# Evicting the first half of the weighted values ahead of the last squares, in a pipelined attention pass with a mixture-of-experts block behind it

## The chip, the cores and the metric

The kernel runs on one core of a Trainium2 chip. The metric is the device time of one execution in microseconds (us), the median of several runs. TensorE (PE) multiplies and transposes into PSUM; ScalarE (ACT) and VectorE (DVE) read PSUM and write SBUF; GpSimd (POOL) works in SBUF; SyncE (SP) issues the transfers. The engines run side by side, each through its own instructions in order, and wait for each other by semaphores.

## The reference, cut to what matters

The change lies in the attention half. In short form:

```python
q = (layernorm(x) @ Wq + bq)        # 16 heads of 128
k = (ctx @ Wk + bk); v = (ctx @ Wv + bv)   # 4 heads of 128
q = rmsnorm(q, qn_w); k = rmsnorm(k, kn_w)
probs = softmax(q @ k.T / sqrt(128) + mask)
x1 = x + tanh(g_xattn) * ((probs @ v) @ Wo)
x2 = layernorm(x1)                  # input of the router and of the experts
router, shared_gate = x2 @ gate_w.T, x2 @ shared_gate_w.T
```

There are 64 sequences of 64 tokens, 256 channels. After it comes the feed-forward half (a shared gated MLP and 8 experts, two for each token), which the change leaves alone.

## The kernel before

`attention_pass` takes the 4096 tokens in 32 tiles of 128 (two sequences each). All products of fp32 values are made as three products of high and low parts: ACT copies a PSUM bank to a rounded high part, DVE subtracts it from the bank for the low part, and PE multiplies high by high, high by low and low by high (`three_products`, lines 62 to 64).

`turns(step)` runs `step(k, p, t)` for t = 0 to 33, in a loop of two steps from t = 2 to 29 and written out before and after it. A step is a software pipeline: it projects tile t, does the softmax, the weighted values and the output product of tile t-1, the second layernorm and the router logits of tile t-2, and prepares x of tiles t+1 and t+2. The order on each engine is the order of the calls, and `has(t, ahead)` says whether tile t+ahead exists.

The PE order of a step, as far as it matters: `project(t, 0..5)` with `turn_probs` between; `weighted_values(u=0)` (line 749, into `work` banks 0 and 1; the last matmul of each bank raises `pv_done[0]` and `pv_done[1]`); `turn_tile` of x for tile t+1; the router logits (line 822, into `yb[:, 0:9]`, raising `lg_done`); `weighted_values(u=1)` (banks 2 and 3); `turn_qk(t, 0)`; `output_heads(t-1, 0)` (into `yb[:, 0:256]`), then `turn_qk(t, 1)`, `output_heads(t-1, 1)` and so on; the scores. The head of `output_heads` has two waits:

```python
if g == 0:
    wait_for(pe, lg_taken, t)
pe.wait_ge(o_split, t * 4 + (2 * (g // 2) + 2))
```

Here t is the tile that `output_heads` is called with, t-1 in step t. `lg_taken` is raised by ACT's eviction of the logits (line 459) once in each step from t = 2 on, so step t waits for the eviction of that same step. `o_split` is raised by DVE's low parts of the weighted values (line 648).

The ACT order of the same stretch: `squares(t, 3)`, `probs_high(t, 1)` (line 408), `squares(t, 4)` (line 399: four squares with a sum along the row, for the norm of the last four heads of q; POOL reads the sums in `rms_norm(t, 4)`, line 341), then a loop over u = 0, 1: for u = 1 first `x_highs(t+1)` (line 392) and the logits; for both the two evictions of `ot_h` (line 465, each waits for `pv_done[b]` and for `y_done`). Then `kt_h`, `v_own`, `qt_h` (line 489).

The DVE order: the low parts of the probabilities (line 626, u = 0 and 1), `x_statistics` of tile t+2 (lines 509 to 513), then for u = 0, 1: for u = 1 first `x_lows(t+1)` (line 523); for both the two low parts `ot_l` (line 648). Then `kt_l` and `q_low`.

Of the kernel before, what the change touches and what calls it, by code (L numbers as in the profile page):

```python
# [53 lines left out]
def wait_for(eng, sem, value):  # L54

    if not isinstance(value, int) or value > 0:
        eng.wait_ge(sem, value)
# [9 lines left out]
def attention_pass(nc, ins, kept, scratch):  # L67
# [10 lines left out]
    with ExitStack() as es:  # L78
# [130 lines left out]
        def at(k, p, ahead):  # L209

            q = p + ahead
            return k + q // 2, q % 2
# [13 lines left out]
        def has(t, ahead):  # L226

            return not isinstance(t, int) or 0 <= t + ahead < T
# [152 lines left out]
        @block.scalar  # L381
        def _(act):
            def split_high(n):
                s, count = raw_ready[n]
                view, high, low, _ = pieces[n]
                act.wait_ge(raw_in[s], count)
                act.activation(high, view(stage[s]), ACT.Copy).then_inc(raw_h, 1)

            def x_highs(t):
                act.wait_ge(x_turned, t + 1)  # L390
                wait_for(act, proj_done, t * 6)
                act.activation(xc_h[:, :, :, :], turn_x, ACT.Copy).then_inc(x_high, 1)

            def squares(t, j):
                act.wait_ge(proj_taken, t * 6 + (j + 1))
                wait_for(act, ms_ready, t * 5 + (j + 1) - 5)
                for h in range(4):
                    col = (QF if j == 0 else (j - 1) * BANK) + h * HD
                    ins_ = act.activation(sq_junk[:, col:col + HD], qk[:, col:col + HD], ACT.Square,  # L399
                                          scale=1.0 / QK_GAIN,  # L400
                                          accum_out=sumsq[:, 4 * j + h:4 * j + h + 1])
                ins_.then_inc(squared, 1)

            def probs_high(t, u):
                act.wait_ge(p_turned, t * 2 + (u - 1))
                for b in range(2):
                    wait_for(act, pv_done[b], t * 2 - 2)
                act.activation(pt_h[:, u, :, :], turn[:, 1 - u, :].rearrange("p (i n) -> p i n", i=GQ),
                               ACT.Copy).then_inc(p_high, 1)

            def exponents(t, u):
                heads = slice(u * Q8, u * Q8 + Q8)
                act.wait_ge(shifted, t * 2 + (u + 1))
                act.activation(probs[:, heads, :], probs[:, heads, :], ACT.Exp).then_inc(expd, 1)  # L414

            turn_x = turn[:, 1, :].rearrange("p (s k n) -> p s k n", s=2, k=KC)
            split_high(0)
            x_highs(0)
            for n in range(1, WO_FIRST):
                split_high(n)  # L420

            def step(k, p, t):
                if has(t, -1):
                    exponents(t - 1, 0)
                if has(t, 0):
                    squares(t, 0)
                if has(t, -1):
                    exponents(t - 1, 1)
                if has(t, 0):
                    squares(t, 1)  # L430
                if has(t, -2):
                    pk, _ = at(k, p, -2)
                    act.wait_ge(x2_turned, t - 1)
                    wait_for(act, lg_done, t - 2)
                    turned = yb[:, C:2 * C].rearrange("p (k n) -> p k n", k=KC)
                    act.activation(x2t[:, :, :], turned, ACT.Copy).then_inc(x2_copied, 1)
                    wait_for(act, x2_out[p], pk * 32)
                    act.activation(x2_h[:, p, :, :], turned, ACT.Copy).then_inc(x2_high, 1)
                if has(t, 0):
                    squares(t, 2)  # L440
                if has(t, -1):
                    probs_high(t, 0)
                if has(t, 0):
                    squares(t, 3)
                if has(t, -1):
                    probs_high(t, 1)
                if has(t, 0):
                    squares(t, 4)
                if isinstance(t, int) and t == 0:
                    act.wait_ge(gate_turned, 1)  # L450
                    act.activation(gate_t[:, :, :], yb[:, 0:KC * (NE + 1)].rearrange("p (k n) -> p k n", k=KC),
                                   ACT.Copy).then_inc(gate_split, 1)
                    act.activation(tanh_g[:, :], kept["gates"][:, :], ACT.Tanh).then_inc(gates_done, 1)
                for u in range(2):
                    if u == 1 and has(t, 1):
                        x_highs(t + 1)
                    if u == 1 and has(t, -2):
                        act.wait_ge(lg_done, t - 1)
                        act.activation(logits[:, bass.ds(t - 2, 1), :], yb[:, 0:NE + 1].unsqueeze(1), ACT.Copy  # L459
                                       ).then_inc(lg_taken, 1)  # L460
                    if has(t, -1):
                        for b in range(2):
                            act.wait_ge(pv_done[b], t * 2 + (u - 1))
                            wait_for(act, y_done, t - 1)
                            act.activation(ot_h[:, u * Q8:u * Q8 + Q8, b * SEQ:b * SEQ + SEQ],
                                           work[:, 2 * u + b, :].rearrange("p (i n) -> p i n", i=Q8),
                                           ACT.Copy).then_inc(o_high, 1)
                if isinstance(t, int) and t == 0:
                    act.wait_ge(w_step, 9)
                if has(t, 0):  # L470
                    act.wait_ge(qk_turned, t * 5 + 1)
                    wait_for(act, s_done, t * 2)
                    act.activation(kt_h[:, :, :], turn[:, 0, :].rearrange("p (h n) -> p h n", h=NKV),
                                   ACT.Copy, scale=w_small[:, 7:8]).then_inc(qk_high, 1)
                    act.wait_ge(proj_taken, t * 6 + 6)
                    for b in range(2):
                        wait_for(act, pv_done[b], t * 2 - 2)
                    act.activation(v_own[:, p, 0, :], v32[:, :], ACT.Copy).then_inc(v_high, 1)
                    for j in range(4):
                        if j == 1:  # L480
                            act.wait_ge(rn_ready, t * 5 + (ACT_NORM + 1))
                            for h in range(GQ):
                                col = (ACT_NORM - 1) * BANK + h * HD
                                n = ACT_NORM * GQ + h
                                ins_ = act.activation(qk[:, col:col + HD], qk[:, col:col + HD], ACT.Copy,
                                                      scale=rnorm[:, n:n + 1])
                            ins_.then_inc(normed_act, 1)
                        act.wait_ge(qk_turned, t * 5 + (j + 2))
                        act.activation(qt_h[:, :, 4 * j:4 * j + 4, :],  # L489
                                       turn[:, 1 - j % 2, :].rearrange("p (h b n) -> p b h n", h=4, b=2),  # L490
                                       ACT.Copy).then_inc(qk_high, 1)
                if isinstance(t, int) and t == 0:
                    for n in range(WO_FIRST, len(pieces)):
                        split_high(n)

            turns(step)(act)

        @block.vector
        def _(dve):
# [101 lines left out]
            def step(k, p, t):  # L601
# [19 lines left out]
                for u in range(2):  # L621
# [13 lines left out]
                        add_bias(t, 5)  # L635
                    if u == 0 and isinstance(t, int) and t == 0:
                        norm_weights()
                if has(t, 2):
                    x_statistics(k + 1, p, t + 2)
                for u in range(2):  # L640
                    if u == 1 and has(t, 1):
                        x_lows(t + 1)
                    if has(t, -1):
                        heads = slice(u * Q8, u * Q8 + Q8)
                        for b in range(2):
                            own = slice(b * SEQ, b * SEQ + SEQ)
                            dve.wait_ge(o_high, t * 4 + (2 * u + b - 3))
                            dve.tensor_tensor(ot_l[:, heads, own],  # L648
                                              work[:, 2 * u + b, :].rearrange("p (i n) -> p i n", i=Q8),
                                              ot_h[:, heads, own], ALU.subtract).then_inc(o_split, 1)  # L650
# [1107 lines left out]
```

## Time and profile before

| | |
|---|---|
| median of 3 runs | 1168.38 us (1167.45 to 1170.39) |
| the profiled execution | 1167.33 us |
| its span, first to last instruction | 1165.6 us |
| attention pass | about the first 768 us of the span |
| PE busy in the span | 94% |
| ACT, DVE, POOL busy | 58%, 71%, 59% |

The profile's page gives the busy time of the engines, the groups of instructions by line and the waits. In the timeline, a row is one instruction or a run of like ones: start, duration, engine, line, operation, what it writes from what, the count, and in square brackets the idle time of the engine ahead of it and whose result ended it. Ends of matmuls are modelled. A start and a duration add up to an end; where two rows of one engine overlap, the next start tells when the engine could take the next instruction.

### The profile page before, as it was taken

How to read it: one execution, taken by the hardware profiler on the slowest of the kernel's cores; microseconds unless marked ns; L12 is line 12 of the kernel's file. 1: busy time of each engine (PE TensorE's matmuls, PEld its weight loads, DVE VectorE, ACT ScalarE, POOL GpSimd, SP SyncE). 2: the span in 40 equal slices, each digit the busy share in tenths (PEclk: the TensorE clock that was granted, in tenths of full speed). 3: DMA queues.
4: the chain of work that ended last, by engine and by line, in shares of the span. 5: the costliest groups of instructions: out<-in, count | busy, mean ns of one | idle time of the engine just before them, and what ended most of it. 6: DMA issues, size and time to landing. Idle time of an engine off the chain costs nothing. (4 is left out here: it accounts for less than half of the span.)

```text
span 1165.6 us, 27434 instructions
## 1 busy us (share of the span) xinstructions
PE 1090.0 (94%) x8498; PEld 963.3 (83%) x8499; DVE 827.3 (71%) x1718; ACT 680.8 (58%) x2324; POOL 683.3 (59%) x881
## 2 busy tenths in 40 slices
PE   5899999999999999999999999848999799999997
PEld 3688888888888888888888888737877799998886
DVE  5878878887887887888788787647444556663666
ACT  5667775776776677677667767422244355553222
POOL 4677776777777677777767777532765000003773
PEclk9899999999999999999999999769999899999999
DMA  8111211121121112112111211154676444444664
GB/s 290 36 43 47 62 61 46 42 78 42 46 68 53 46 46 74 43 45 72 48 46 51 69 38 34 37 166 156 214 250 214 132 136 131 133 128 141 203 208 127
DMA packets 103152, 113.72 MB, mean 98 GB/s; under 512 B 10169, under 2 KB 90434, under 8 KB 102722
## 3 DMA queue, kind: packets, MB, share of 16 engines
q1 hardware_dynamic: 89666, 87.89, 24.1%
q0 software_dynamic: 6144, 16.79, 4.3%
q10 hardware_dynamic: 7296, 8.46, 2.4%
q8 instruction: 26, 0.43, 0.2%
q14 instruction: 20, 0.16, 0.0%
HBM read 62.76 MB, written 50.33 MB: 97 GB/s over the span
## 5 line engine op out<-in xcount | busy, mean ns | idle before, releaser
L399 ACT ACTIVATE sq_junk<-qk 128x128 bf16<-128x128 f32 x640 | 188.5, 298 | 58.3 <-DVE qk L541 58.0
L1204 POOL DMA_INDIRECT ex_all<-sorted_y,slot x64 | 66.3, 1036 | 185.7 <-DMA sorted_y<-raw_p 166.5
L343 POOL TENSOR_TENSOR rnorm<-meansq,neg_half 128x4 f32<-128x4 f32 x160 | 161.5, 1010 | 12.5
L62 PE MATMUL yb<-wo_h,ot_h 128*128 128x256 f32 x512 | 155.6, 304 | 12.6 <-DVE ot_l L648 12.6
L528 DVE TENSOR_TENSOR qt_l<-turn,qt_h 128x512 f16<-128x512 f32 x128 | 85.6, 689 | 89.1 <-ACT qt_h L489 89.1
L64 PE MATMUL yb<-wo_h,ot_l 128*128 128x256 f32 x512 | 145.2, 284 | 0.0
L63 PE MATMUL yb<-wo_l,ot_h 128*128 128x256 f32 x512 | 144.7, 283 | 0.0
L348 POOL TENSOR_TENSOR qk<-qk,rnorm 128x512 f32<-128x512 f32 x128 | 133.2, 1040 | 10.0
L325 POOL TENSOR_TENSOR probs<-probs,row_max 128x512 f32<-128x512 f32 x64 | 68.9, 1076 | 98.9 <-DVE row_max L565 98.9
L399 ACT ACTIVATION_READ_ACCUMULATOR sq_junk<-qk 128x1 f32 x640 | 121.5, 190 | 0.0
L541 DVE TENSOR_TENSOR qk<-work,bias 128x512 f32<-128x512 f32 x160 | 105.9, 679 | 18.5 <-PE work L64 18.5
L62 PEld LDWEIGHTS yb<-wo_h,ot_h 128*128 128x128 f32 x512 | 97.8, 191 | 19.7 <-ACT logits L459 11.3
L489 ACT ACTIVATE qt_h<-turn 128x512 f16<-128x512 f32 x128 | 73.0, 596 | 58.9 <-PE turn L722 56.5
L62 PE MATMUL work<-wq_h,xc_h 128*128 128x512 f32 x256 | 105.0, 410 | 1.5 <-DVE wq_l L504 1.5
L414 ACT ACTIVATE probs<-probs 128x512 f32<-128x512 f32 x64 | 40.0, 625 | 106.5 <-POOL probs L325 106.5
L63 PE MATMUL work<-wq_l,xc_h 128*128 128x512 f32 x256 | 102.2, 399 | 0.0
L64 PE MATMUL work<-wq_h,xc_l 128*128 128x512 f32 x256 | 101.9, 398 | 0.0
L332 POOL TENSOR_TENSOR probs<-probs,row_inv 128x512 f32<-128x512 f32 x64 | 66.8, 1044 | 57.2 <-DVE row_inv L550 57.2
L1236 ACT ACTIVATE act_s<-ps 128x512 f32<-128x512 f32 (+1 forms) x48 | 28.6, 597 | 122.5 <-PE ps L64 122.5
L63 PEld LDWEIGHTS yb<-wo_l,ot_h 128*128 128x128 f32 x512 | 98.3, 192 | 0.0
L64 PEld LDWEIGHTS yb<-wo_h,ot_l 128*128 128x128 f32 x512 | 97.3, 190 | 0.0
L722 PE MATMUL turn<-ident,qk 128*128 128x128 f32 x640 | 93.7, 277 | 3.7 <-DVE xc_l L523 2.4
(217 smaller groups left out, 3465.3 us busy)
## 6 DMA issues: line engine op xcount, KB each, us to landing
sorted_x<-zeros SPq DMA_DIRECT2D x32, 288.0 KB, 2.7
raw_p<-sorted_x SPq DMA_DIRECT2D x36, 256.0 KB, 2.8
sorted_y<-raw_p SPq DMA_DIRECT2D x36, 256.0 KB, 2.2
xt<-in_x_dram SPq DMA_DIRECT2D x32, 128.0 KB, 2.2
ct<-in_ctx_dram SPq DMA_DIRECT2D x32, 128.0 KB, 2.2
xr<-in_x_dram SPq DMA_DIRECT2D x32, 128.0 KB, 2.0
x_scratch<-x SPq DMA_DIRECT2D x32, 128.0 KB, 1.7
x_scratch<-xn SPq DMA_DIRECT2D x32, 128.0 KB, 1.8
```

Source lines behind the costliest of these rows:

```text
L62: eng.matmul(out, stat_hi, mov_hi, start=first, stop=False)
L63: eng.matmul(out, stat_hi, mov_lo, start=False, stop=False)
L64: return eng.matmul(out, stat_lo, mov_hi, start=False, stop=last)
L325: pool.tensor_tensor(probs[:, heads, :], probs[:, heads, :], row_max[:, heads].unsqueeze(2).broadcast_to([P, Q8, SEQ]), ALU.subtract).then ...
L332: pool.tensor_tensor(probs[:, heads, :], probs[:, heads, :], row_inv[:, heads].unsqueeze(2).broadcast_to([P, Q8, SEQ]), ALU.mult).then_inc ...
L343: pool.tensor_tensor(rnorm[:, s], meansq[:, s], neg_half[:, s], ALU.pow).then_inc(rn_ready, 1)
L348: pool.tensor_tensor(part, part, rnorm[:, s].unsqueeze(2).broadcast_to([P, 4, HD]), ALU.mult).then_inc(normed, 1)
L399: ins_ = act.activation(sq_junk[:, col:col + HD], qk[:, col:col + HD], ACT.Square, scale=1.0 / QK_GAIN, accum_out=sumsq[:, 4 * j + h:4 * j ...
L489: act.activation(qt_h[:, :, 4 * j:4 * j + 4, :], turn[:, 1 - j % 2, :].rearrange("p (h b n) -> p b h n", h=4, b=2), ACT.Copy).then_inc(qk_ ...
L528: dve.tensor_tensor(qt_l[:, :, 4 * j:4 * j + 4, :], turn[:, 1 - j % 2, :].rearrange("p (h b n) -> p b h n", h=4, b=2), qt_h[:, :, 4 * j:4 ...
L541: dve.tensor_tensor(dst, work[:, bank_of[j], :], bias[:, col:col + BANK], ALU.add).then_inc(proj_taken, 1)
L722: ins_ = pe.transpose(turn[:, bank, i * P:i * P + P], qk[:, col + i * HD:col + (i + 1) * HD], ident[:, :])
```

## The change

ACT calls `squares(t, 4)` not ahead of the loop over u but inside it, ahead of what u = 1 does: so after the two evictions of `ot_h` for u = 0, and ahead of `x_highs`, of the logits and of the evictions for u = 1. DVE calls `x_statistics(t+2)` in the same place of its own loop: after the two low parts `ot_l` for u = 0, ahead of `x_lows`. No instruction is added, removed or altered. In step 0 the squares also come behind the eviction of the gate's weights and the tanh of the gates.

```diff
@@ ACT
                 if has(t, -1):
                     probs_high(t, 1)
-                if has(t, 0):
-                    squares(t, 4)
...
                 for u in range(2):
+                    if u == 1 and has(t, 0):
+                        squares(t, 4)
                     if u == 1 and has(t, 1):
                         x_highs(t + 1)
                     if u == 1 and has(t, -2):
@@ DVE
-                if has(t, 2):
-                    x_statistics(k + 1, p, t + 2)
                 for u in range(2):
+                    if u == 1 and has(t, 2):
+                        x_statistics(k + 1, p, t + 2)
                     if u == 1 and has(t, 1):
                         x_lows(t + 1)
```

## Rows read from the trace of the kernel before

**Rows 1.** The page, busy time: engine, us (share of the span), instructions.
```profile
PE 1090.0 (94%) x8498; PEld 963.3 (83%) x8499; DVE 827.3 (71%) x1718; ACT 680.8 (58%) x2324; POOL 683.3 (59%) x881
```
**Rows 2.** Busy time by stretch: PE, PEld, DVE, ACT, POOL, granted clock, DMA.
```profile
100.00:700.00 600.00, 589.83 (x5170) 519.56 (x5171) 485.46 (x954) 417.57 (x1625) 448.46 (x612) 1.00 0.17 53
```
**Rows 3.** Waits of PE in the attention pass: us in total, times, longest.
```profile
PE yb L62 <- DVE ot_l L648: 12.6, 31, 0.8
```
**Rows 4.** The logits' eviction (line 459), attention pass: register instructions ahead, and who waited.
```profile
L459 ACTq FUSED_REGOPS  x26: 51/51/57, 120.8 to 686.0; - x26
...
  PEld yb L62: 11.3, 17
```
**Rows 5.** Timeline of PE, the step that starts at 425.64 us.
```profile
435.40 0.39 PE L749 MATMUL work<-pt_h,v_own 64*128 64x256 f32 x2
...
436.09 0.28 PE L749 MATMUL work<-pt_h,v_own 64*128 64x256 f32 x2
...
438.13 0.66 PE L722 MATMUL turn<-ident,qk 128*128 128x128 f32 x4
439.13 0.39 PE L62 MATMUL yb<-wo_h,ot_h 128*128 128x256 f32 x1 [0.34 <-DVE ot_l L648]
...
440.65 0.60 PE L722 MATMUL turn<-ident,qk 128*128 128x128 f32 x4
441.00 0.36 PE L62 MATMUL yb<-wo_h,ot_h 128*128 128x256 f32 x1
```
**Rows 6.** Timeline of PE, the step ahead of it.
```profile
413.43 0.28 PE L749 MATMUL work<-pt_h,v_own 64*128 64x256 f32 x2
...
415.47 0.65 PE L722 MATMUL turn<-ident,qk 128*128 128x128 f32 x4
416.56 0.36 PE L62 MATMUL yb<-wo_h,ot_h 128*128 128x256 f32 x1 [0.44 <-DVE ot_l L648]
```
**Rows 7.** Timeline of ACT, the step of Rows 5.
```profile
436.00 0.30 ACT L399 ACTIVATE sq_junk<-qk 128x128 bf16<-128x128 f32 x1
...
437.17 1.07 ACT L465 ACTIVATE ot_h<-work 128x512 fp32r<-128x512 f32 x2
438.12 0.60 ACT L392 ACTIVATE xc_h<-turn 128x512 fp32r<-128x512 f32 x1
438.60 0.19 ACT L459 ACTIVATE logits<-yb 128x9 f32 x1
...
441.29 0.60 ACT L489 ACTIVATE qt_h<-turn 128x512 f16<-128x512 f32 x1 [0.42 <-PE turn L722]
```
**Rows 8.** Timeline of ACT, the step of Rows 6.
```profile
413.34 0.30 ACT L399 ACTIVATE sq_junk<-qk 128x128 bf16<-128x128 f32 x1
...
415.94 0.19 ACT L459 ACTIVATE logits<-yb 128x9 f32 x1
```
**Rows 9.** Timeline of DVE, both steps, that of Rows 5 first.
```profile
437.02 0.41 DVE L509 BATCH_NORM_STATS2 stats<-xt 128x6 f32<-128x256 f32 x1
...
437.79 1.29 DVE L648 TENSOR_TENSOR ot_l<-work,ot_h 128x512 fp32r<-128x512 f32 x2
...
415.12 1.29 DVE L648 TENSOR_TENSOR ot_l<-work,ot_h 128x512 fp32r<-128x512 f32 x2 [0.24 <-ACT ot_h L465]
```
**Rows 10.** Timeline of PE and ACT behind the last tile's projections.
```profile
751.09 0.41 PE L749 MATMUL work<-pt_h,v_own 64*128 64x256 f32 x2
...
751.54 1.08 ACT L465 ACTIVATE ot_h<-work 128x512 fp32r<-128x512 f32 x2 [0.98 <-PE work L749]
```
**Rows 11.** Timeline of the weight loads (PEld), the step of Rows 5.
```profile
435.40 0.18 PEld L749 LDWEIGHTS work<-pt_h,v_own 64*128 64x128 f32 x2 [0.17 <-issue]
```
**Rows 12.** Timeline of POOL, the step of Rows 5: the fifth sums are read.
```profile
441.74 0.20 POOL L341 TENSOR_TENSOR meansq<-sumsq,eps 128x4 f32<-128x4 f32 x1
```
**Rows 13.** Timeline of SP, the two steps: x of a tile ahead is loaded.
```profile
415.61 0.36 SPq L236 DMA_DIRECT2D xt<-in_x_dram  x1
...
437.99 0.37 SPq L236 DMA_DIRECT2D xt<-in_x_dram  x1
```

## What the time was predicted to be

> **What bounds the kernel now.** The page's busy times come first: PE is busy for 94% of the span, the other engines for 58 to 71% [rows 1]. The stretch view from 100 to 700 us, inside the attention pass that the change touches, shows PE at 589.8 of 600 us at a granted clock of 1.00, which is the level of 2.4 GHz [rows 2]. So a step costs what PE needs plus where PE stands still. The waits of PE in that pass have one that comes back in every step: the output product waits 31 times for DVE's low parts `ot_l`, 12.6 us together [rows 3].
>
> The timeline gives its full size. Where nothing holds PE, the output product starts 0.35 us after the four transposes ahead of it (441.00 - 440.65). For the first output product of a step it is 439.13 - 438.13 = 1.00 us in one step and 416.56 - 415.47 = 1.09 us in the other [rows 5, 6]. The stall is 0.65 and 0.74 us, 0.69 on average, more than the bracket says because a matmul's tail counts as busy. Between the starts of these two products lie 439.13 - 416.56 = 22.57 us.
>
> What releases PE? The low parts end at 437.79 + 1.29 = 439.08 and 415.12 + 1.29 = 416.41 [rows 9], and PE starts 0.05 and 0.15 us later. But the code has a second wait at this place, for the logits, and they end at 438.60 + 0.19 = 438.79 and 415.94 + 0.19 = 416.13 [rows 7, 8]: 0.29 and 0.28 us ahead of the low parts. The second releaser is so near that the profile puts 17 of the weight loads' waits down to it [rows 4]. That **0.28 us** is all that can be won at the low parts before the logits hold PE.
>
> **DVE's part.** `x_statistics` takes 437.79 - 437.02 = 0.77 us of DVE [rows 9] ahead of the low parts and goes behind them. Its result is wanted by POOL at the end of its step, behind the work that POOL begins at 441.74 [rows 12], so it is hidden with some 2.5 us to spare. It issues no transfer. The x that it reads was loaded one step earlier (415.61; what SP issues at 437.99 is a later tile) [rows 13], so no queue is moved past another. Cost: nothing. By itself it frees nothing either: in the earlier step DVE already stands 0.24 us waiting for ACT's `ot_h` ahead of its low parts [rows 9].
>
> **ACT's part.** Now ACT does squares (436.00 to 437.17, 1.17 us), two evictions (437.17 to 438.12, 0.95), `x_highs` (0.48 to the next start), logits [rows 7]. After: evictions, squares, `x_highs`, logits. The logits stay behind the same instructions, so their time moves only by what ACT waits at the head of the row. There it has a new wait: the evictions need `pv_done`, and the last products of `weighted_values(0)` end at 436.09 + 0.28 = 436.37 and 413.43 + 0.28 = 413.71 [rows 5, 6]. From the modelled end to ACT's start I take 0.04 us: the transposes of 440.65 end at 441.25 and `qt_h` starts at 441.29 [rows 5, 7], and behind the last projections the same pair, weighted values and eviction, shows 751.50 and 751.54 [rows 10]. So ACT starts its evictions at 436.41 and 413.75, where it could have started squares at 436.00 and 413.34 [rows 7, 8]: **a wait of 0.41 us in both steps**. Behind it in ACT's queue stand the squares, `x_highs`, the logits, and PE waits for these.
>
> An eviction ahead of squares may cost ACT 0.02 us more than one ahead of another eviction (the 0.95 for two is 0.475 each; I allow 0.50). So the logits end at 438.79 + 0.43 = 439.22, where the low parts would have ended about 438.3 (DVE free at 437.02, two low parts of 1.29). PE is then released 439.22 - 439.08 = 0.14, in the earlier step 416.56 - 416.41 = 0.15 us later than now: **+0.15 us a step**, not a gain.
>
> Two terms the trace does not show. First, PE's wait for `o_split` stands behind that for `lg_taken`: today the last wait blocks, after the change the first does, and the second is gone through afterwards. Its price is bounded by 0 and by the 0.17 us of issue time that the weight load behind three waits shows [rows 11]; I take 0.05, near a third of it, as this is one wait and not three. Second, ACT's wait for `y_done` stands behind the one for `pv_done`, with register work that took 51 ns at the logits [rows 4]; [rows 10] has the same pair of waits and shows no extra, though outside the loop, so I take 0 with an upper end of 0.05. On the other side, PE's start 0.05 us after its release in one step and 0.15 in the other [rows 5, 6, 9] might become 0.05 in both, 0.05 less on average. So a step changes by +0.20 us, between 0.15 - 0.05 = +0.10 and 0.15 + 0.17 + 0.05 = +0.37.
>
> The Trainium skill, "Perfetto Trace Analysis", section "Identifying Dependency Chains", says that an instruction that waits on several engines can get extra semaphore instructions ahead of it for the further conditions. "Advanced Engine Details and Errata", section "Network/Comms", prices the reading of a semaphore by the sequencer on TRN2 at 50 to 100 ns; by that estimate the second wait costs 29 steps x 0.05 to 0.10 = 1.5 to 2.9 us, no run here shows it by itself.
>
> **What else moves, and its cover.** The squares end about 436.41 + 0.98 + 1.17 = 438.6; POOL reads their sums at 441.74 [rows 12], 3.1 us later. `x_highs` starts at 438.55, and the low part behind it ends by 439.9 (0.60 for the high part, 1.29 / 2 for the low); PE wants it at 440.65 [rows 5]. The second pair of evictions slips by 0.43, as do `kt_h` and `v_own`; ACT has 0.42 us idle ahead of `qt_h` [rows 7], and PE, later itself, asks for that later too. These cost nothing. Were a cover gone, its step would pay at most the slip, 0.43 us.
>
> **The sum.** Both evictions, squares, `x_highs` and logits meet in the steps t = 2 to 30: 29 x 0.20 = +5.8 us. Step 1 has no logits, step 31 no `x_highs`; there the stall shrinks, by at most the longest, 0.8 us [rows 3], each; I take 0.9 for both. Step 0 puts the squares behind two small instructions while the weights still come in: nothing. Together +4.9 us on the profiled execution's 1167.33 us, 1172.2 us; the median of the runs is 1.05 us above that execution, so 1168.4 + 4.9 = **1173.3 us**. Ends: 29 x 0.10 - 1.6 = +1.3 and 29 x 0.37 = +10.7, that is 1169.7 and 1179.1 us.
>
> **The rivals.** (a) The stall is only renamed. The 0.15 us loses its two extras or the lag shrinks, and the price is 29 x 0.10 to 0.15 minus 0.9, +2.0 to +3.5 us: 1170.4 to 1171.9 us. For it: in [rows 10] nothing comes on top of the 0.04 us. Against it: there the waits are outside the loop.
>
> (b) Faster: ACT does not wait at the head. The 0.41 us rests on ends of matmuls that are modelled. The point that decides is a wait of 0.28 us: below it the logits come ahead of today's low parts. With no wait at all the gain is 29 x 0.28 + 0.9 = 9.0 us, 1159.4 us. Against it: the same modelled end agrees within 0.04 us with two observed starts [rows 7, 10].
>
> (c) Faster still: PE gets back the stall, because the low parts are ready ahead. That needs the logits' wait not to bind: 31 x 0.69 = 21.4 us, 1147 us. The second releaser at 0.28 us [rows 7, 8] and the order of the calls speak against it. The Trainium skill, "Perfetto Trace Analysis", section "Optimization Strategy", advises to find the gaps on the limiting engine, see which semaphore blocks it, and make that dependency start sooner; followed for the releaser that the waits name, `ot_l`, it is this case. The trace disagrees, as the next releaser is 0.28 us behind.
>
> (d) Slower by more: the second waits cost their upper ends, 0.30 to 0.37 us a step, 1176 to 1179 us. Nothing but [rows 11] speaks for it.
>
> **How the numbers follow.** About 0.3%, 3.5 us, is what a measurement can tell from no change. Forecast, +0.15 to +0.30 us a step (+3.5 to +7.8 us): 0.50. (a) 0.33. (d) 0.10. (b) 0.05, (c) 0.02. A step change below 0.15 us is "same": 0.33, and a little of (b), 0.01. Slower: 0.50 + 0.10 = 0.60. Faster: 0.06. The range takes in (a), the forecast and most of (d), 1168.5 to 1178 us; it leaves out (b), (c) and the top of (d), some 1 in 10, and a run's own scatter.
>
> **What would show it.** Right: the waits of ACT gain a row "`ot_h` from PE's weighted values", some 30 times, about 0.3 us each in the trace (to the modelled end of the instruction ahead); the first low parts end near 438.3 in the step of [rows 5], some 0.8 us ahead of PE's start; the logits end 0.05 to 0.2 us ahead of PE's start; PE's stall grows from 0.69 to about 0.9 us and a step from 22.6 to 22.8 us. Wrong: logits that end earlier than now, relative to the transposes of the probabilities (then (b)); a PE start that follows the low parts (then (c)); a new wait at the transposes of q or at `x_lows` (then a cover that I put at nothing is gone).

## The result: the stall at the output product changed its releaser and grew by an eighth of a microsecond

The changed kernel took 1171.58 us (median; 1168.67 to 1177.47), the kernel before in the same series 1168.89 us (1165.47 to 1172.88). The ratio is 1.0027, 95% interval 1.0015 to 1.0039: slower, by 2.7 us, and within the 0.3% that the prediction set as the bound of "the same". The profiled execution took 1172.73 us with a span of 1171.0 us. It differs from that of the kernel before by more than the medians do, by 5.4 us, but only 2.5 us of this lie in the attention pass: the first output product of step 31 starts at 735.55 in place of 733.03. The rest lies behind it, in code that the change leaves alone; from that start to the end, the twelve profiles of this document take 432.5 to 436.0 us.

The waits in the attention pass of the changed kernel (us in total, times, longest) name a new releaser and a new wait:

```profile
PE yb L62 <- ACT logits L459: 14.9, 30, 0.6
...
ACT ot_h L465 <- PE work L749: 11.8, 33, 1.4
```

Where [rows 3] had 31 waits for DVE's `ot_l`, the first output product now waits 30 times for ACT's eviction of the logits. And ACT waits for the weighted values 33 times, where the kernel before shows 2 such waits. The timeline shows both. First PE, the two steps that answer to those of [rows 5] and [rows 6]:

```profile
437.52 0.28 PE L749 MATMUL work<-pt_h,v_own 64*128 64x256 f32 x2
...
439.55 0.66 PE L722 MATMUL turn<-ident,qk 128*128 128x128 f32 x4
440.76 0.38 PE L62 MATMUL yb<-wo_h,ot_h 128*128 128x256 f32 x1 [0.55 <-ACT logits L459]
...
414.80 0.28 PE L749 MATMUL work<-pt_h,v_own 64*128 64x256 f32 x2
...
416.83 0.66 PE L722 MATMUL turn<-ident,qk 128*128 128x128 f32 x4
417.96 0.38 PE L62 MATMUL yb<-wo_h,ot_h 128*128 128x256 f32 x1 [0.47 <-ACT logits L459]
```

Then ACT, the step of 440.76 and two rows of the one ahead of it:

```profile
436.93 0.60 ACT L408 ACTIVATE pt_h<-turn 128x512 fp32r<-128x512 f32 x1
437.83 1.09 ACT L465 ACTIVATE ot_h<-work 128x512 fp32r<-128x512 f32 x2 [0.30 <-PE work L749]
438.80 0.31 ACT L399 ACTIVATE sq_junk<-qk 128x128 bf16<-128x128 f32 x1
...
439.97 0.59 ACT L392 ACTIVATE xc_h<-turn 128x512 fp32r<-128x512 f32 x1
440.45 0.18 ACT L459 ACTIVATE logits<-yb 128x9 f32 x1
...
415.11 1.08 ACT L465 ACTIVATE ot_h<-work 128x512 fp32r<-128x512 f32 x2 [0.30 <-PE work L749]
...
417.73 0.18 ACT L459 ACTIVATE logits<-yb 128x9 f32 x1
```

And DVE in the same step:

```profile
438.46 1.29 DVE L648 TENSOR_TENSOR ot_l<-work,ot_h 128x512 fp32r<-128x512 f32 x2
439.67 0.42 DVE L509 BATCH_NORM_STATS2 stats<-xt 128x6 f32<-128x256 f32 x1
```

Read them from the weighted values on. They end at 437.52 + 0.28 = 437.80, ACT starts the evictions at 437.83. It could have started at 436.93 + 0.49 = 437.42, so its wait is 0.41 us. The 0.49 us is what `pt_h` took until the next start in the kernel before, where the squares start behind it at 436.00 [rows 7]:

```profile
435.51 0.60 ACT L408 ACTIVATE pt_h<-turn 128x512 fp32r<-128x512 f32 x1
```

DVE's low parts are ready at 438.46 + 1.29 = 439.75; PE, with its transposes at 439.55, could have gone on at 439.90. So the change did what it says: the low parts no longer hold PE. But the squares now stand ahead of the logits, these end at 440.45 + 0.18 = 440.63, and PE starts at 440.76.

The stall, measured as before against the 0.35 us of an unhindered start, is 440.76 - 439.55 - 0.35 = 0.86 and 417.96 - 416.83 - 0.35 = 0.78 us, where [rows 5, 6] gave 0.65 and 0.74. The first output products of steps 2 and 30 start at 77.61 and 710.47 in the trace before and at 77.08 and 713.45 in the one after: 22.60 us a step became 22.73, that is 0.125 us more. Steps 1 and 31, where logits or `x_highs` are missing, gained 0.55 and 0.46 us of stall (0.78 to 0.23, 1.09 to 0.63). 29 x 0.125 - 1.0 = +2.6 us; the trace has +2.5 at step 31, and the medians differ by 2.7. Between 100 and 700 us PE is at the 2.4 GHz level (granted clock 1.00) in both kernels, so the clock has no part in it.

### The profile page after: what moved, and what is told of

Read it like the earlier page. It is cut to its first block and busy times, and to the rows that moved or that the text cites. A ratio compares the mean times of both kernels' runs of the same rounds, so it can differ in the third digit from the quotient of the medians.

```text
span 1171.0 us, 27434 instructions
## 1 busy us (share of the span) xinstructions
PE 1093.0 (93%) x8498; PEld 964.4 (82%) x8499; DVE 828.5 (71%) x1718; ACT 684.0 (58%) x2324; POOL 682.9 (58%) x881
```

## Experiments

**Theory A:** PE is held by the later of two releasers, the low parts and the logits; the change made the first earlier and the second later by ACT's wait for the weighted values. **Rivals:** the late squares or the late `x_highs` cost by themselves (B); the moved `x_statistics` costs (C); ACT's wait is absorbed (D).

### Each part alone

ACT's part alone is the changed kernel with `x_statistics` back in its old place; DVE's part alone the kernel before with `x_statistics` moved.

> Only ACT's part of the change: the squares of q4 behind the first two evictions; x_statistics stays where it was. Theory A (PE is held by the logits, which ACT reaches behind the squares): DVE's low parts come 0.77 us later than in the changed kernel, still about 0.1 us ahead of the logits, so the time is that of the changed kernel, +0.1 to +0.4% on the kernel before, PE's stall about 0.8 us. Rival C (the moved x_statistics is what costs, by delaying x_lows): the time of the kernel before, within 0.1%.

> Only DVE's part: x_statistics behind the first two low parts; ACT's order as before. Theory A: nothing, within 0.1% of the kernel before, because DVE's low parts wait for ACT's eviction at the same time as x_statistics filled; DVE shows about 0.7 us more of waiting for ot_h in each step, PE's stall stays 0.6 to 0.75 us. Rival C: +0.2 to +0.4%, the loss of the changed kernel.

Measured: ACT's part 1172.23 us, ratio 1.0017 (1.0003 to 1.0030); DVE's part 1169.29 us, ratio 0.9994 (0.9979 to 1.0009). The waits between 100 and 700 us, of ACT's part alone and then of DVE's part alone:

```profile
PE yb L62 <- ACT logits L459: 13.7, 27, 0.6
```
```profile
DVE ot_l L648 <- ACT ot_h L465: 19.9, 27, 0.8
```

The loss comes with ACT's part, and with the same releaser: a step takes 22.74 us there, and 22.61 with DVE's part alone. (A step is here and below the mean of neighbouring steps in the loop.) Moving `x_statistics` alone turns its time into waiting for ACT, 0.74 us in each of 27 steps. Rival C falls.

### The logits ahead of the squares

```diff
                 for u in range(2):
+                    if u == 1 and has(t, -2):
+                        act.wait_ge(lg_done, t - 1)
+                        act.activation(logits[...], yb[...], ACT.Copy).then_inc(lg_taken, 1)
                     if u == 1 and has(t, 0):
                         squares(t, 4)
                     if u == 1 and has(t, 1):
                         x_highs(t + 1)
-                    if u == 1 and has(t, -2):
-                        act.wait_ge(lg_done, t - 1)
-                        act.activation(logits[...], yb[...], ACT.Copy).then_inc(lg_taken, 1)
```

> The changed kernel with one more move: ACT evicts the router's logits right behind the first two evictions, ahead of the squares of q4; x_highs stays behind the squares. Theory A: logits end at about 439.0 where the changed kernel's trace has 440.63, the low parts end at 439.75, PE is ready at 439.90, so the stall of 0.8 us at the first output product goes; a new wait of some 0.2 us comes ahead of the transposes of q4, which need the low part of q1 that ACT and DVE bring. A step of about 22.1 us in place of 22.74, 1150 to 1160 us. Rival B (the loss comes from the late squares or from the late x_highs, whose place is the same here): 1169 to 1173 us as in the changed kernel.

Measured: 1156.2 us, ratio 0.988 (0.9861 to 0.9899). One eviction of 0.18 us, put 1.6 us earlier, turns the loss into a gain of 14 us, with squares and `x_highs` still behind the evictions as in the changed kernel: rival B falls for the loss. The timeline of ACT, of PE and of DVE shows what is next:

```profile
432.28 0.18 ACT L455 ACTIVATE logits<-yb 128x9 f32 x1
...
432.97 0.66 PE L722 MATMUL turn<-ident,qk 128*128 128x128 f32 x4
433.38 0.36 PE L62 MATMUL yb<-wo_h,ot_h 128*128 128x256 f32 x1
...
435.04 0.65 PE L722 MATMUL turn<-ident,qk 128*128 128x128 f32 x4
...
434.22 0.69 DVE L523 TENSOR_TENSOR xc_l<-turn,xc_h 128x512 fp32r<-128x512 f32 x1 [0.50 <-ACT xc_h L392]
```

The output product starts 0.41 us after the transposes, 0.06 more than unhindered. But the transposes of q1 start 435.04 - 433.38 = 1.66 us after it, where [rows 5] shows 440.65 - 439.13 = 1.52. They wait for `x_lows`, which ends at 434.22 + 0.69 = 434.91 and itself waits 0.50 us for ACT. A step takes 22.20 us, not the 22.1 expected.

### The logits and `x_highs` ahead of the squares

```diff
                 for u in range(2):
-                    if u == 1 and has(t, 0):
-                        squares(t, 4)
                     if u == 1 and has(t, 1):
                         x_highs(t + 1)
                     if u == 1 and has(t, -2):
                         act.wait_ge(lg_done, t - 1)
                         act.activation(logits[...], yb[...], ACT.Copy).then_inc(lg_taken, 1)
+                    if u == 1 and has(t, 0):
+                        squares(t, 4)
```

> The changed kernel with x_highs and the logits both ahead of the squares of q4 (the run before had only the logits ahead). In its trace PE no longer stalls at the first output product, but 0.14 us ahead of the transposes of q1 and 0.06 behind them, where DVE's x_lows ends 0.13 us before PE starts. Theory A: x_highs, now late behind the squares, is what is next; ahead of them it comes 1.2 us sooner and the 0.15 to 0.2 us go: a step of 22.0 to 22.05 in place of 22.20 us, 1149 to 1154 us. Rival E (something else holds q1's transposes): 1155 to 1158 us as the run with the logits alone.

Measured: 1152.01 us, ratio 0.9846 (0.9826 to 0.9866), the lowest ratio of all: a step takes 22.05 us. ACT in one step, and one row of the waits between 100 and 700 us:

```profile
428.17 0.61 ACT L392 ACTIVATE xc_h<-turn 128x512 fp32r<-128x512 f32 x1
428.65 0.20 ACT L457 ACTIVATE logits<-yb 128x9 f32 x1
428.71 0.33 ACT L399 ACTIVATE sq_junk<-qk 128x128 bf16<-128x128 f32 x1
```
```profile
PEld turn L722 <- POOL qk L348: 2.6, 11, 0.3
```

What is left of waiting at PE's transposes is named after POOL's norm of q.

### The logits first, without DVE's part

> The run with the logits ahead of the squares, but without DVE's part: x_statistics stays ahead of the low parts. Theory A: the low parts end 0.77 us later, at the same place in the step as in the kernel before (DVE free, 0.77, two of 1.29), and release PE as there: a step of 22.6 us, 1166 to 1171 us, no gain. Rival F (x_statistics is hidden and worth nothing anywhere, as its run alone showed): 1155 to 1158 us.

This is the kernel with the logits ahead of the squares, with `x_statistics` back ahead of the low parts. Measured: 1158.66 us, ratio 0.9911 (0.9891 to 0.9931). The expectation missed; the time is nearly, not quite, that of the kernel with both. DVE and PE in one step:

```profile
433.36 0.41 DVE L509 BATCH_NORM_STATS2 stats<-xt 128x6 f32<-128x256 f32 x1
433.81 0.18 DVE L513 BATCH_NORM_AGGREGATE moments<-stats 128x2 f32<-128x6 f32 x1
...
433.91 1.29 DVE L648 TENSOR_TENSOR ot_l<-work,ot_h 128x512 fp32r<-128x512 f32 x2
...
434.48 0.66 PE L722 MATMUL turn<-ident,qk 128*128 128x128 f32 x4
435.25 0.39 PE L62 MATMUL yb<-wo_h,ot_h 128*128 128x256 f32 x1
```

`x_statistics` takes 433.91 - 433.36 = 0.55 us, not the 0.77 that was read off [rows 9]: there DVE was in part waiting for ACT between the two. PE follows the low parts (433.91 + 1.29 = 435.20) with a stall of 0.42 us, so DVE's part, worth nothing alone, takes away this stall once the logits are out of the way. Only part of that reaches the time (ratio 0.9911 against 0.988, a step of 22.34 against 22.20), since with `x_statistics` moved the wait for `x_lows` comes in its place.

### Half of the squares ahead of the evictions

Two of the four squares (`squares` is given their numbers) fill ACT's wait for the weighted values; in the changed kernel, and in the one with `x_highs` and logits first.

```diff
+                if has(t, 0):
+                    squares(t, 4, range(0, 2))
...
                     if u == 1 and has(t, 0):
-                        squares(t, 4)
+                        squares(t, 4, range(2, 4))
```

> The changed kernel with the four squares of q4 split: two stay ahead of the evictions and fill ACT's wait for the weighted values, two come behind, still ahead of x_highs and of the logits. ACT then has no wait at the head (0.58 us of squares against a wait of 0.41). Theory A: the logits end where they did before the change and release PE, 0.28 us ahead of the old low parts: 22.32 us a step, 29 x 0.28 + 1 = 9 us faster than the kernel before, 1157 to 1163 us. Rival B (the loss comes from squares behind the evictions, not from the wait): 1168 to 1172 us.

> Both: two squares ahead of the evictions, then x_highs and the logits, then the other two squares. Theory A: the evictions start 0.17 us later than with all squares behind (0.58 against 0.41), so the low parts end at PE's need or 0.05 us past it, while everything behind on ACT is 0.4 us earlier than there: 22.0 to 22.1 us a step, 1148 to 1154 us, the same as or a little below the run with x_highs and logits ahead. If the 0.17 us is what decides: 1155 to 1158 us.

Measured: 1160.08 us, ratio 0.9922 (0.9903 to 0.9940), and 1154.38 us, ratio 0.9868 (0.9845 to 0.9892). The first, ACT and PE in one step:

```profile
410.73 0.30 ACT L400 ACTIVATE sq_junk<-qk 128x128 bf16<-128x128 f32 x1
411.02 1.07 ACT L469 ACTIVATE ot_h<-work 128x512 fp32r<-128x512 f32 x2
...
413.04 0.19 ACT L463 ACTIVATE logits<-yb 128x9 f32 x1
...
412.57 0.66 PE L726 MATMUL turn<-ident,qk 128*128 128x128 f32 x4
413.28 0.39 PE L62 MATMUL yb<-wo_h,ot_h 128*128 128x256 f32 x1
```

ACT no longer waits, the logits still hold PE (413.23, start at 413.28), and a step takes 22.33 us, 0.27 less than before. That is the 0.28 us between the two releasers of [rows 7 to 9], measured by itself: filling ACT's wait in the changed kernel gains 0.40 us a step, and only two squares are moved for it. So the loss is the wait's, not that of squares behind the evictions. In the second kernel splitting gains nothing further: its time is just above the range expected, and every other step keeps a stall of 0.15 us, as the low parts come later by what the two squares take.

### ACT's wait by itself

The kernel before, with ACT made to wait for the weighted values ahead of the squares; once as the first of the three waits there (shown), once as the last.

```diff
                 if has(t, 0):
+                    if has(t, -1):
+                        act.wait_ge(pv_done[0], t * 2 - 1)
                     squares(t, 4)
```

> The kernel before, with ACT made to wait for the weighted values of the first half (pv_done of bank 0) ahead of the squares of q4, at the place where the changed kernel waits for them; nothing else is moved. Theory A: the wait is 0.41 us and everything behind it on ACT, evictions and logits, slips by as much, and PE with it: +0.4 us a step in 30 steps, +12 us, about 1181 us. Rival D (ACT's wait is absorbed by slack between ACT and PE): within 0.3% of the kernel before.

> The kernel before with ACT's wait for the weighted values ahead of the squares of q4 once more, but as the last of the three waits there instead of the first. With the wait first, ACT started 0.17 us after the modelled end of the weighted values (ot_h starts 0.03 us after it) and a step took 23.16 us. Theory G (waits that stand behind the one that blocks are gone through afterwards and cost 0.14 us): the start comes 0.03 to 0.05 us after the end, a step takes 23.02 to 23.05 us, 1181 to 1184 us. Rival (the 0.14 us belongs to squares, whatever the order): 23.16 us a step, 1185 to 1189 us.

Measured: 1187.45 and 1187.49 us, both with a ratio of 1.0147 (1.0123 to 1.0171). The wait goes through to PE (rival D falls), and it is longer than expected. PE and ACT, wait first and then wait last:

```profile
422.68 0.28 PE L751 MATMUL work<-pt_h,v_own 64*128 64x256 f32 x2
...
422.10 0.60 ACT L408 ACTIVATE pt_h<-turn 128x512 fp32r<-128x512 f32 x1
423.13 0.31 ACT L399 ACTIVATE sq_junk<-qk 128x128 bf16<-128x128 f32 x1 [0.43 <-DVE v L543]
```
```profile
422.32 0.28 PE L751 MATMUL work<-pt_h,v_own 64*128 64x256 f32 x2
...
422.72 0.31 ACT L401 ACTIVATE sq_junk<-qk 128x128 bf16<-128x128 f32 x1 [0.38 <-DVE v L543]
```

The row is put down to DVE's `v`, but the squares wait for the fifth of a tile's six counts of that semaphore and `v` raises the sixth; with the wait last, squares of one step start at 122.36, ahead of the end of `v` at 121.71 + 0.68 = 122.39. By the times it is PE. With the wait first, ACT starts at 423.13, 0.17 us after 422.96, and waits 423.13 - 422.59 = 0.54 us in place of the 0.41 that it waits ahead of an eviction. A step takes 23.16 us, 0.56 more than before: the wait, one to one. With the wait last it starts 0.12 us after the end and a step takes 23.10 us, so the time that theory G forecast (1181 to 1184 us) was missed.

The difference to the evictions' 0.03 us does not belong to the squares, though, as the rival has it. The loop runs from t = 4 to 29 (not from 2, as said above), and in the steps that are written out ahead of it and behind it, the same squares of the wait-first kernel start 0.03 us after the weighted values, here at 75.64 + 0.28 = 75.92:

```profile
75.64 0.28 PE L751 MATMUL work<-pt_h,v_own 64*128 64x256 f32 x2
75.95 0.31 ACT L399 ACTIVATE sq_junk<-qk 128x128 bf16<-128x128 f32 x1 [0.30 <-PE work L751]
```

What differs is what ACT's sequencer does between release and start: register and semaphore instructions, which have rows of their own (a `q` behind the engine's name; count, ns, first and last start). Those in the two steps above, wait first and then wait last:

```profile
L395 ACTq ALU_OP  x1: 35/35/35, 423.0 to 423.0; - x1
L57 ACTq EVENT_SEMAPHORE  x1: 17/17/17, 423.1 to 423.1; - x1
```
```profile
L398 ACTq EVENT_SEMAPHORE  x1: 38/38/38, 422.6 to 422.6; - x1
```

With the wait first, a register instruction and a semaphore instruction of the two waits behind it (lines 395 and 57) run after the release in each of the 26 steps of the loop, and in the five steps outside it neither does: 0.17 against 0.03 us. With the wait last, the wait itself is a semaphore instruction of its own in all 31 steps, and the lag is 0.11 to 0.12 us in all of them. So theory G's mechanism holds in the loop, 0.13 us of waits gone through after the release; its time was missed because putting the wait last did not bring the lag down to 0.03.

### PE's two waits in the other order

> The changed kernel with the two waits of PE ahead of the first output product in the other order: first o_split, then lg_taken, which is the one that blocks. Theory G: PE starts 0.05 us after the end of the logits in every step, where the changed kernel shows 0.05 in one and 0.13 in the other of the loop's two steps: 0.04 us a step less, 1 us. Rival (the second wait costs nothing on PE; the 0.08 us are something else of the loop's first step): the same lags, the time of the changed kernel within 0.1%.

```diff
-                if g == 0:
-                    wait_for(pe, lg_taken, t)
                 pe.wait_ge(o_split, t * 4 + (2 * (g // 2) + 2))
+                if g == 0:
+                    wait_for(pe, lg_taken, t)
```

Measured: 1174.0 us, ratio 1.0031 (1.0018 to 1.0045), which cannot be told from the changed kernel's 1.0027. ACT and PE in two steps:

```profile
442.09 0.18 ACT L459 ACTIVATE logits<-yb 128x9 f32 x1
...
442.42 0.35 PE L62 MATMUL yb<-wo_h,ot_h 128*128 128x256 f32 x1 [0.56 <-ACT logits L459]
...
464.84 0.18 ACT L459 ACTIVATE logits<-yb 128x9 f32 x1
...
465.16 0.36 PE L62 MATMUL yb<-wo_h,ot_h 128*128 128x256 f32 x1 [0.55 <-ACT logits L459]
```

PE starts 0.15 and 0.14 us after the logits, with the blocking wait last. With the blocking wait first, in the changed kernel, it was 0.13 and 0.05. The time is the one that the rival expected, but the lags are neither 0.05 in every step nor the same as there. The sequencer's rows of the two waits tell why; first those of the changed kernel, in the steps of 440.76 and 417.96, then those of the kernel before, in the steps of 439.13 and 416.56, then that of this run in the step of 442.42 (line 57 is here the wait for the logits, line 771 is that for the low parts):

```profile
L771 PEldq FUSED_REGOPS  x1: 37/37/37, 440.7 to 440.7; - x1
...
L771 PEldq EVENT_SEMAPHORE  x1: 51/51/51, 417.1 to 417.1; - x1
```
```profile
L771 PEldq FUSED_REGOPS  x1: 37/37/37, 438.8 to 438.8; - x1
...
L771 PEldq EVENT_SEMAPHORE  x1: 51/51/51, 416.5 to 416.5; - x1
```
```profile
L57 PEldq EVENT_SEMAPHORE  x1: 51/51/51, 442.3 to 442.3; - x1
```

The lag is 0.05 us where nothing of the sequencer stands between the release and the start. It is 0.13 where the register work of the second wait runs after the logits (440.7, behind 440.63), and 0.145 where the wait that blocks is a semaphore instruction of its own (416.5 in the kernel before, 442.3 in this run). In the kernel before, the register work was hidden: it ran at 438.8, ahead of the end of the low parts at 439.08. In the changed kernel the semaphore instruction is the one that is hidden, at 417.1, ahead of the end of the logits at 417.91. This holds in all 29 steps from 2 to 30 of both kernels: the register work stands in 13 of them, the semaphore instruction in the other 16.

## Why the prediction was right, and where it was off

**The mechanism** held at each place named: ACT waits 0.41 us (forecast 0.41), the low parts come 440.76 - 439.75 = 1.0 us ahead of PE's start (forecast 0.8, though its own sums give 439.13 + 0.20 - 438.3 = 1.0), the logits 0.05 to 0.13 us ahead of it. One of the signs of being wrong did appear, a new wait at `x_lows`, 0.3 us in each of 27 steps between 100 and 700 us:

```profile
DVE xc_l L523 <- ACT xc_h L392: 7.8, 27, 0.3
```

It does not hold PE: the transposes of q1 start at 442.27, 1.51 us after the first output product, where [rows 5] has 1.52. The range held the time, and the direction was right. The likeliest outcome of the forecast, slower by over 0.3% with 0.60, did not come; what came is rival (a), which had 0.33, with +2.0 to +3.5 us. The half-split squares measured rival (b)'s price, 9.0 us forecast, 9.1 by the ratio 0.9922; that rival did not come about because ACT does wait, and starts 0.03 us behind the modelled end, where 0.04 was taken.

**The term that was mis-sized** is what PE's two waits add to the release. The prediction put the second wait at +0.05 us, and the gain from a shorter lag, up to 0.05, only into its lower end. That made +0.20 us a step and 1173.3 us. Measured, the second wait costs 0.08 us in 13 of 29 steps, +1.0 us together, and the lag shrinks from 0.145 to 0.05 in the other 16, -1.5 us together [rows 5, 6, 9]. So the mean lag went from 0.10 to 0.09 us: the two terms nearly cancel. The release itself came 0.13 us later, where 0.14 and 0.15 were forecast. What is left is 0.13 - 0.02 = +0.11 us of stall a step, where the starts of the steps show 0.125.

The Trainium skill's statements on this wait (the pages "Perfetto Trace Analysis", section "Identifying Dependency Chains", and "Advanced Engine Details and Errata", section "Network/Comms") gave an estimate of 1.5 to 2.9 us for 29 steps. The trace agrees that a wait can become a semaphore instruction of its own ahead of the instruction, here in 16 of 29 steps of either kernel; but what the second wait costs behind the release is the 1.0 us above, and the measurement decides.

**Steps 1 and 31** were taken at 0.9 us for both and gave 1.0. The sum with the measured terms is 29 x 0.11 - 1.0 = +2.2 us, and +2.6 with the 0.125 of the step starts; +2.7 was measured. The prediction did not work out that the second wait and the shorter lag would nearly cancel: that the time came out inside rival (a)'s span is in part luck.

**One reading was wrong without harm:** `x_statistics` was sized as 0.77 us from two starts, of which 0.22 were DVE's wait for ACT. The prediction used it to cost nothing, which the run with DVE's part alone confirms. Taken over into the expectation of the logits-first kernel without DVE's part, it accounts for some 6 (29 x 0.22) of the 7 us by which the time came below that forecast.

## What to carry to other kernels

When an instruction has two waits, look up when each was satisfied, not only the one that came last; the difference between them, here 0.28 us, is all that making the last one earlier can gain. What is put ahead of a queue to please one consumer delays every other consumer behind it, so list what else that queue releases, down to an eviction of 9 columns: putting that one first was worth 14 us against the kernel before. A wait that is long satisfied is not always free: look in the sequencer's rows for what it still does after the release. A gap between the starts of two instructions is a duration only if nothing waited in it.

## What the runs showed of the hardware that was not expected

How long after a release an engine starts depended here on what its sequencer still had to go through. ACT started 0.03 us after the modelled end of the weighted values, for the evictions (437.80 to 437.83) and for the squares outside the loop (75.92 to 75.95); 0.17 us after it where a register and a semaphore instruction of later waits ran in between; and 0.12 us where the blocking wait was a semaphore instruction of its own. PE started 0.05, 0.13 and 0.145 us after its releaser in the like cases. What decides which of several waits becomes an instruction of its own stays open.

The Trainium skill, "Perfetto Trace Analysis", section "Optimizing Scalar/DVE Operations", gives ACT a larger access overhead on SBUF than on PSUM, 93 against 51 ns. No run here shows it in the start behind a release: the squares, which read SBUF, and the evictions, which read PSUM, both start 0.03 us after the weighted values where nothing runs in between.
